# Transposing the 32x32 blocks of a triangular inverse with VectorE's block transpose in place of second products on TensorE

### Which function is being tuned?

```python
def step(S, inp):
    q_t, k_t, v_t, g_t, b_t = inp
    S = S * jnp.exp(g_t)[..., None, None]
    kv_mem = jnp.einsum('bhk,bhkv->bhv', k_t, S)
    delta = (v_t - kv_mem) * b_t[..., None]
    S = S + jnp.einsum('bhk,bhv->bhkv', k_t, delta)
    o_t = jnp.einsum('bhk,bhkv->bhv', q_t, S)
    return (S, o_t)
```

### What does the change do?

In Z0 the second product goes; the evacuation adds only the plain block (columns 16 to 31 of 32), and VectorE then transposes the 32x32 blocks of the chunk's four heads within G. The semaphore v_z0 now counts twice per chunk, and W1 on TensorE and DG on ScalarE wait for the second count. In Z1 the product that gave the transposed lower-left block goes, and the copy of it out of PSUM becomes a transpose that reads the plain block in PSUM; it is issued ahead of the two copies to Z.

```diff
                     elif step == "Z0":
                         pe.wait_ge(v_w0, n + 1)
                         for h in range(HG):
-                            at = P + h * HB
+                            at = P + h * QB
                             for b in range(4):
-                                nc.tensor.matmul(X[quarter(b), at:at + QB], WL0[c % 2][quarter(b), h, :],
-                                                 G[quarter(b), c * HG + h, 0:QB], start=True, stop=True)
-                            for b in range(4):
-                                mm = nc.tensor.matmul(X[quarter(b), at + QB:at + HB], G[quarter(b), c * HG + h, 0:QB],
-                                                      WL0[c % 2][quarter(b), h, :], start=True, stop=True)
+                                mm = nc.tensor.matmul(X[quarter(b), at:at + QB], WL0[c % 2][quarter(b), h, :],
+                                                      G[quarter(b), c * HG + h, 0:QB], start=True, stop=True)
                         mm.then_inc(pe_z0, 1)
                     elif step == "W1":
-                        pe.wait_ge(v_z0, n + 1)
+                        pe.wait_ge(v_z0, 2 * n + 2)
...
                     elif step == "Z1":
                         pe.wait_ge(v_w1, n + 1)
                         for h in range(HG):
                             for b in (0, 2):
-                                nc.tensor.matmul(X[quarter(b), P + h * QB:P + (h + 1) * QB],
-                                                 WL1[c % 2][quarter(b + 1), h, :],
-                                                 G[quarter(b + 1), c * HG + h, 0:QB], start=True, stop=True)
-                            mm = nc.tensor.matmul(X[quarter(1), 2 * P + h * QB:2 * P + (h + 1) * QB],
-                                                  G[quarter(1), c * HG + h, 0:QB],
-                                                  WL1[c % 2][quarter(1), h, :], start=True, stop=True)
+                                mm = nc.tensor.matmul(X[quarter(b), P + h * QB:P + (h + 1) * QB],
+                                                      WL1[c % 2][quarter(b + 1), h, :],
+                                                      G[quarter(b + 1), c * HG + h, 0:QB], start=True, stop=True)
                         mm.then_inc(pe_z1, 1)
...
                     elif step == "DG":
-                        act.wait_ge(v_z0, n + 1)
+                        act.wait_ge(v_z0, 2 * n + 2)
...
                     elif step == "Z0":
                         dve.wait_ge(pe_z0, n + 1)
-                        nc.vector.tensor_tensor(G[:, hs, SB:HB - SB], G[:, hs, SB:HB - SB],
-                                                of_heads(X[:, P:3 * P], HB)[:, :, SB:HB - SB], ALU.add).then_inc(v_z0, 1)
+                        nc.vector.tensor_tensor(G[:, hs, SB:QB], G[:, hs, SB:QB],
+                                                of_heads(X[:, P:2 * P], QB)[:, :, SB:QB], ALU.add).then_inc(v_z0, 1)
+                        dve.wait_ge(v_z0, 2 * n + 1)
+                        nc.vector.transpose(G[:, hs, QB:HB], G[:, hs, 0:QB]).then_inc(v_z0, 1)
...
                     elif step == "Z1":
                         dve.wait_ge(pe_z1, n + 1)
+                        nc.vector.transpose(ZT[quarter(1), hs, 0:QB], of_heads(X[quarter(0), P:2 * P], QB))
                         for b in (0, 2):
-                            nc.vector.tensor_copy(Z[quarter(b), hs, quarter(b + 1)],
-                                                  of_heads(X[quarter(b), P:2 * P], QB))
-                        nc.vector.tensor_copy(ZT[quarter(1), hs, 0:QB],
-                                              of_heads(X[quarter(1), 2 * P:3 * P], QB)).then_inc(v_z1, 1)
+                            ins = nc.vector.tensor_copy(Z[quarter(b), hs, quarter(b + 1)],
+                                                        of_heads(X[quarter(b), P:2 * P], QB))
+                        ins.then_inc(v_z1, 1)
```

### What does the profiler show before the change?

One profiled execution on the slowest core, in us unless ns is written; L12 is line 12 of the kernel. 1 busy time (PEld: TensorE's weight loads), 2 busy tenths in 40 slices (PEclk: granted clock), 3 DMA queues, 4 the chain that ended last, 5 costly groups with the idle time before them and its releaser, 6 DMA issues. The chain is left out here.

```text
span 2241.5 us, 46952 instructions
## 1 busy us (share of the span) xinstructions
PE 2097.5 (94%) x17386; PEld 1290.8 (58%) x17386; DVE 1385.5 (62%) x3525; ACT 1117.8 (50%) x3675; POOL 533.4 (24%) x554
## 2 busy tenths in 40 slices
PE   8999999999999999999999999999988999869980
PEld 3566656575666566665657565666655545435540
DVE  3777676777777676867677777777752433322227
ACT  5565657575756566565747575665632000012222
POOL 0022213140312122221304131222213211123332
PEclk9999999999999899999999999999999999979995
DMA  4102031110102030202112010201122984223336
GB/s 176 50 12 62 12 94 69 38 58 11 59 10 80 25 99 11 62 16 53 53 54 95 11 60 9 62 12 59 53 93 75 205 205 114 66 62 109 104 97 223
DMA packets 132131, 157.84 MB, mean 70 GB/s; under 512 B 83761, under 2 KB 89521, under 8 KB 124994
## 3 DMA queue, kind: packets, MB, share of 16 engines
q1 hardware_dynamic: 124642, 134.37, 21.8%
q0 software_dynamic: 7264, 20.47, 2.9%
HBM read 110.87 MB, written 44.00 MB: 69 GB/s over the span
## 5 line engine op out<-in xcount | busy, mean ns | idle before, releaser
L229 PE MATMUL bank<-xb,W 128*128 128x512 f32 x1536 | 740.9, 607 | 8.2 <-DMA W<-in_w_qkvz 8.2
L263 DVE SCALAR_TENSOR_TENSOR acc<-raw,cw,acc 128x512 f32<-128x512 f32 x576 | 449.6, 783 | 68.6 <-ACT acc L252 59.4
L229 PEld LDWEIGHTS bank<-xb,W 128*128 128x128 f32 x1536 | 271.4, 192 | 227.3 <-issue 210.8
L232 PE MATMUL bank<-W,xb 128*128 128x512 f32 x512 | 240.6, 599 | 0.0
L985 POOL TENSOR_TENSOR o<-o,oin 128x512 f32<-128x512 f32 x32 | 44.2, 1382 | 514.7 <-DVE o L952 514.7
L985 POOL TENSOR_TENSOR o<-o,zs 128x512 f32<-128x512 f32 x32 | 43.7, 1365 | 484.2 <-DVE o L952 484.2
L249 ACT COPY hist<-bank 128x3 f32<-128x3 f32 x192 | 31.3, 163 | 240.4 <-PE bank L229 238.4
L232 PEld LDWEIGHTS bank<-W,xb 128*128 128x128 f32 x512 | 92.4, 190 | 96.1 <-issue 94.1
L252 ACT ACTIVATE acc<-bank,cw 128x512 f32<-128x512 f32 x192 | 135.4, 705 | 0.0
L1146 PE MATMUL bank<-W,xb 128*128 128x512 f32 x288 | 132.5, 611 | 0.3 <-PEq L521 0.3
L645 PE MATMUL bank<-qk 128*128 128x256 f32 x512 | 121.2, 380 | 1.1 <-DVE UP L875 0.9
(11 more groups left out here) (202 smaller groups left out, 3930.5 us busy)
## 6 DMA issues: line engine op xcount, KB each, us to landing
xb<-in_xT SPq DMA_DIRECT2D x16, 1024.0 KB, 6.2
W<-in_w_qkvz SPq DMA_DIRECT2D x16, 1024.0 KB, 5.3
gb<-g_d SPq DMA_DIRECT2D x16, 1024.0 KB, 8.6
oT_d<-oT SPq DMA_DIRECT2D x64, 256.0 KB, 2.4
xb<-oT_d SPq DMA_DIRECT2D x11, 1024.0 KB, 8.3
x_d<-x SPq DMA_DIRECT2D x32, 256.0 KB
W<-y_d SPq DMA_DIRECT2D x32, 256.0 KB, 3.0
wgu<-in_w_gu SPq DMA_DIRECT2D x8, 768.0 KB, 15.7
```

The costliest lines, as they stand in the source:

```text
L229: mm = self.nc.tensor.matmul(b[:, :], self.W[:, u // HG, k, (u % HG) * P:(u % HG + 1) * P], x[:, k, :], start=k == 0, stop=k == KD - 1)
L232: mm = self.nc.tensor.matmul(b[:, :], x[:, k, u * P:(u + 1) * P], self.W[:, 3, k, :], start=k == 0, stop=k == KD - 1)
L263: self.nc.vector.scalar_tensor_tensor(ac[:, :], rw[:, tap:tap + BT], self.cw[:, n // NB, u * TAPS + tap:u * TAPS + tap + 1], ac[:, :], ALU ...
```

### How fast was the old version?

| what | value |
|---|---|
| time, median of 3 runs | 2241.38 us (2239.17 to 2246.55) |
| profiled execution | 2243.25 us, span of its trace 2241.5 us |
| busy over the span | PE 94%, weight loads (PEld) 58%, VectorE (DVE) 62%, ScalarE (ACT) 50%, GpSimd (POOL) 24% |
| stretch 128 to 1700 us (all of the inverse lies in it) | PE 1540.72 of 1572.00 us, DVE 1132.82, ACT 965.02, POOL 383.24 us; granted clock 0.99 |
| PE instructions | 17386 products and as many weight loads |

### Did it help?

New time over old: 0.9892, so faster.

The changed kernel takes 2219.98 us (median of 4 runs) beside 2242.76 us before (4 runs on the same chip): a ratio of 0.9892, 95% interval 0.9868 to 0.9916, which is 24 us off (19 to 30); the two medians lie 22.8 us apart.

What follows compares the result with a forecast made beforehand. The prediction took TensorE to bound the changed stages, with room on VectorE. Z0's halved products give 19 us, new waits at chunk 0 cost some 7 us, Z1 counts nothing: 12 us off, 2229 us, range 2214 to 2240.

Steps and rivals of the forecast that it cites:

- the case that this wait would be covered: Chunk 0 of a stage: if the wait for add and transpose is covered, the time is about 2222 us.
- TensorE bounds these stages: Changed stages: TensorE is busy 1540.72 of 1572.00 us, VectorE at 1132.82 us has room; its work costs only where TensorE waits.
- Halving Z0's products: Z0: 64 instructions take 0.75 us, W0's 32 take 0.45 us; worth 0.30 us for each of 64 chunks, 19 us.
- Z1's third product: Z1: a third of the instructions goes, but all 24 take only 0.44 us, so nothing is counted.
- The forecast's comparison with W1: Z1's 24 instructions take as long as W1's 16, said to keep the same two row quarters in use.
- A new wait at the first chunk of each stage: Chunk 0: Z0.1 takes 0.45 us; add, transpose and hops about 0.8 us; waits 0.4 us in 16 stages, some 7 us.
- The transpose itself: VectorE after Z0's add: a 128x128 transpose takes about 0.25 us, 0.3 us with the wait on the add.
- the way to 2260 us: W1 and ScalarE's copies hold TensorE up some 0.6 us at all 64 chunks, 38 us against 19; chance of slower 0.07.
- the sum of 19 us gained less 7 us of new waits: Whole kernel: Z0's gain less the waits at chunk 0 is 12 us, so 2229 us.

### Why was the prediction right on direction and range, and short by half?

The forecast was 2229 us (12 us off, range 2214 to 2240); measured were 2219.98 us, 24 us off (19 to 30). The main cause of the measured gain is the halved run of small products on TensorE in Z0 (the step that completes the 32x32 blocks), which pays twice: once as product time (TensorE's busy time in the attention part falls by 17.3 us), and once because, by all that the traces show, the run hardly outpaces the arrival of its instructions any more (idle time that nothing in the profile accounts for, named "issue" there, falls from 14.8 to 0.9 us). A new wait of 6.3 us for the transpose, and 2.5 us more of waiting at the start of stages, are paid back. With Z0's products issued twice in the changed kernel, the transposes still on VectorE, the ratio to the kernel before is 0.9991 (0.9978 to 1.0004): no gain clear of the noise is left. The forecast also named 2222 us, for the case that this wait would be covered; that the measured time lies 2 us from it is luck, as the wait came, and idle time that the forecast did not count outweighed it.

- **TensorE bounds these stages: right.** VectorE took on 22.4 us of busy time up to the end of the attention part (1211.97 to 1234.36 us), and that part still became 22.8 us shorter.
- **Halving Z0's products is worth 0.30 us per chunk, 19 us: right.** Its group went from 0.75 to 0.45 us, as the equal group of W0, the step before it, had shown; 17.3 us of busy time went.
- **Z1's third product is worth nothing: right for the products.** Z1 takes 0.44 us with 24 instructions and with 16. With the Z1 part alone the kernel gained 3.6 us (0.2 to 7.1); its busy time stayed (1672.14 to 1671.49 us), and what went was idle time, 14.8 to 11.7 us. The forecast's comparison with W1 is wrong in one point: W1 and Z1 each use two quarters of TensorE's rows, but W1 the first and third and Z1 the second and fourth.
- **A new wait at the first chunk of each stage, 16 times 0.4 us, some 7 us: right.** The trace shows TensorE waiting for the transpose 16 times, 0.4 us at most, 6.3 us in all. The transpose itself was under-sized, 312 ns for an estimated 250. That all 64 chunks would wait, the way to 2260 us, did not come about.
- **The step that failed: the sum of 19 us gained less 7 us of new waits.** It took the time of TensorE in these stages to be its products and the waits for other engines. The profile of before already held a third item, 14.8 us of idle time put down to "issue" (waiting for nothing that the profile shows) at the products of Z0 and Z1, which the change thins out, and of W1 between them, and the sum left it out. With it and the measured terms the sum reads 17.3 + 13.9 - 6.3 - 2.5, or 22.4 us of the 22.8 us that the attention part lost.

That this third item depends on how close the instructions stand is shown by two runs. With one 128x512 product moved in between the Z0 products of a stage's first two chunks in the kernel before, and nothing taken out, the idle time fell to 2.9 us and the time by 8.5 us (5.6 to 11.2). With the products of Z0 issued twice in the changed kernel it was back at 12.2 us. That it is a wait for instructions rests on the trace: each of the 13 pieces of the kernel before, and of the 31 in the other traces, ends 2.2 to 2.9 us after a 16 KB packet of instructions has started, wherever in the series it falls. The Trainium skill (Runtime: NRT & Kernel Launch, "Instruction fetch mechanics") has instructions arrive in 16 KiB blocks of 256, and the cost of crossing a block "mostly hidden". The trace agrees on the block (20 packets fewer for 5120 instructions fewer), and most of the 141 packets had no such idle time behind them; in 13 places the crossing was not hidden and cost 0.5 to 2.1 us. How far ahead the engine asks for a block was not tried.

### What carries over to other kernels?

Where a bounding engine runs through a dense series of tiny instructions, read its idle time put down to "issue" as a cost of that series: leaving instructions out gains it besides their own time. Setting one long product in the middle of the series, with nothing left out, took away 11.9 of 14.8 us of it here, and 8.5 us off the time. What a small product costs is read from a group's first start and last end beside a group of equal shape, not from its count: halving Z0 gained 0.30 us a chunk, taking a third out of Z1 gained no product time. Work moved to an engine with room is still paid for where the list of steps has nothing between the producer and its reader, and filling that gap can give back less than the wait's length when another wait moves up (in one trace each, 6.0 us of wait were taken away and the attention part ended 3.2 us earlier; the run times show no difference).

### What did the runs show of the hardware that was not expected?

- TensorE stood still, by all that the trace shows for want of instructions, 13 times in the kernel before, 0.5 to 2.1 us each, in series of small products. As many instructions as a packet holds, 256, take 1.31 us where nothing stops them; the packet takes 0.9 to 1.4 us to move, and the engine goes on 2.2 to 2.9 us after its start.
- The longest of these standstills was followed by a lower clock: in the kernel before, TensorE stood still for 1.50 us in W0 and for 2.12 us in Z0 between 743 and 749.3 us, and from 750.9 us its granted clock was 1.2 GHz for 13.7 us, where an instruction of a 128x512 product took 1.06 us (median) in place of 0.59 us. No run tried whether the one brings the other.
- VectorE's block transpose of 128x128 takes 312 ns and of 128x512 689 ns: a quarter of the elements is 45% of the time. Out of PSUM, 32x128 takes 306 ns, 22 ns more than the copy of that size (284 ns) which it replaced, and it places the block on other partitions than it read.
